# A transformer stack on one core: the last part of two of four groups in chunks of two batches, with new SiLU buffers and a new order of all steps

### What does this kernel compute?

```
x = x + L0_xattn(_layernorm(x), ctx)     # auto-correlation attention: top delays, aggregation
x = x + L0_ffn(_layernorm(x))            # 2 layers: rotary local attention + gated feed-forward
x = x + L1_xattn(_layernorm(x), ctx)     # below
x = x + L1_ffn(_layernorm(x))            # below

# L1_xattn(char, sub)
scores  = (Q_char @ K_sub^T) * scale;  char2sub = softmax(scores)  @ V_sub
scores2 = (Q_sub @ K_char^T) * scale;  sub2char = interp(softmax(scores2) @ V_char)
gate = sigmoid([char2sub, sub2char] @ Wg^T + bg)
out  = gate * char2sub + (1 - gate) * sub2char

# L1_ffn(x)
h = bit_linear(x, w1)          # act_quant of x per token, w1 ternary
h = depthwise_conv1d(h)        # 3 taps along the tokens
h = silu(h)
out = bit_linear(h, w2)        # act_quant of h per token, w2 ternary
```

### Which lines change?

The last part of groups 2 and 3 is done in two chunks of two batches; groups 0 and 1 keep one chunk of four. Every step of the last part up to `hc`, and `ffn`, takes the chunk's number, its instructions cover the chunk's batches, and its semaphore counts follow the new list. `sil`, and the quantised values written over it, now lie in the batch's own `gated` buffer, so the wait of `h` for `hq` two batches earlier is gone. Each chunk's result is stored by itself. The next group's context is loaded once `qs`, `ks` and `vs` have read it, where before it was behind `g`. ORDER is new from end to end, with other places for the steps of all groups. The diff, cut to its core (the other steps of the last part are rewritten in the same manner):

```diff
+CHUNKS = {g: ((0, 2), (2, 4)) if g in (2, 3) else ((0, NB),) for g in range(NG)}
...
-    gu.3.1.1.0 gu.3.1.1.1 gu.3.1.1.2 h.2.0 h.2.1 hq.2.0 hqT.2.0 hq.2.1 down.3.1.0 hqT.2.1 h.2.2 h.2.3 hq.2.2 hqT.2.2
-    hq.2.3 down.3.1.1 hqT.2.3 ffn.2 vs.3 ks.3 qs.3 z_moments.3 zn.3 zT.3 qc.3 kc.3 s1.3 s2.3 p1.3 p2.3 vc.3 p1T.3
-    c2s.3 a.3 s2c.3 g.3 mix.3 mixT.3 quant.3 dT.3 hc.3.0 hc.3.1 hc.3.2 hc.3.3 h.3.0 h.3.1 hq.3.0 hqT.3.0 hq.3.1
-    hqT.3.1 h.3.2 h.3.3 hq.3.2 hqT.3.2 hq.3.3 hqT.3.3 ffn.3
...
+    z_moments.3.0 hc.2.1.3 qs.3.1 down.3.1.1 h.2.0 zn.3.0 h.2.1 z_moments.3.1 zT.3.0 qc.3.0 kc.3.0 hq.2.0 hqT.2.0
+    zn.3.1 hq.2.1 h.2.2 hqT.2.1 h.2.3 hq.2.2 zT.3.1 s1.3.0 qc.3.1 hqT.2.2 hq.2.3 kc.3.1 s2.3.0 s1.3.1 p1.3.0 s2.3.1
+    p2.3.0 vc.3.0 p1T.3.0 p1.3.1 p2.3.1 vc.3.1 ffn.2.0 hqT.2.3 p1T.3.1 c2s.3.0 a.3.0 c2s.3.1 a.3.1 s2c.3.0 ffn.2.1
+    s2c.3.1 g.3.0 mix.3.0 g.3.1 mix.3.1 mixT.3.0 mixT.3.1 quant.3.0 quant.3.1 dT.3.0 hc.3.0.0 dT.3.1 hc.3.1.0
+    hc.3.0.1 hc.3.0.2 hc.3.0.3 hc.3.1.1 hc.3.1.2 h.3.0 h.3.1 hq.3.0 hc.3.1.3 hqT.3.0 hq.3.1 h.3.2 hqT.3.1 h.3.3
+    hq.3.2 hqT.3.2 hq.3.3 ffn.3.0 hqT.3.3 ffn.3.1
...
+def batches_of(g, c):
+
+    return range(*CHUNKS[g][c])
...
-        gated = sb("gated", [128, 5 * 512])
+        gated = sb("gated", [128, NB, 5, 128])
         attn = sb("attn", [128, 3 * NB * S + 3 * 512])
         qcT, kcT, vc, aT = (within(cross, 512 * n, [128, NB, 128]) for n in range(4))
-        c2sT, s2cT, gt = (within(gated, 512 * n, [128, NB, 128]) for n in range(3))
-        mix = within(gated, 3 * 512, [128, 2, NB, 128])
+        c2sT, s2cT, gt, diff, summed = (gated[:, :, n, :] for n in range(5))
+        yq, yd = c2sT, s2cT
+        sil = gated[:, :, 0:4, :].rearrange("p b a t -> p b (a t)")
...
-        sil = within(cross, 0, [128, 2, DHID])
-        silq = within(cross, 1024, [128, 2, DHID])
...
-            def next_last_context(g):
-                if g + 1 < NG:
-                    banks.wait_read(sp, g, "g")
+            def next_last_context(g, c):
+                if g + 1 < NG and [n for h, n in steps_of("qs") if h == g][-1] == c:
+                    for n in range(len(CHUNKS[g])):
+                        for name in ("vs", "ks", "qs"):
+                            banks.wait_read(sp, g, (name, n))
                     load_context(g + 1, ctxF, ctxF_loaded)
 
-            def store(g):
-                banks.wait_read(sp, g, "ffn")
-                x3_stored.raised_by(sp.dma_start(
-                    bass.AP(out.tensor, g * (NB * T * D), [[D, T], [T * D, NB], [1, D]]), x3[:, :, :]))
+            def store(g, c):
+                a, b = CHUNKS[g][c]
+                banks.wait_read(sp, g, ("ffn", c))
+                x3_stored[a].raised_by(sp.dma_start(
+                    bass.AP(out.tensor, (NB * g + a) * (T * D), [[D, T], [T * D, b - a], [1, D]]), x3[:, a:b, :]))
...
+            def last_moments(g, name, c, src):
+                moments(g, lambda b: src[:, b, :], fsteps, fstats, fmeanvar, fvareps, fvar_ready, batches_of(g, c))
+
+            def z_moments(g, c):
+                for pair in range(PAIRS):
+                    if CHUNKS[g][c][0] <= 2 * pair < CHUNKS[g][c][1]:
+                        banks.wait_read(dve, g, ("down", LAYERS - 1, pair))
+                last_moments(g, "z_moments", c, x2)
...
-            def mixed(g):
-
-                banks.wait_filled(dve, g, "mixT")
-                x3_stored.wait(dve, g - 1, 1)
-                ins = dve.tensor_tensor(x3[:, :, :].rearrange("p b d -> p (b d)"), banks.of(g, "mixT")[:, :],
-                                        x2[:, :, :].rearrange("p b d -> p (b d)"), ALU.add)
-                banks.frees(g, "mixT", ins)
-                banks.wait_read(dve, g, "mixT")
-                moments(g, lambda b: x3[:, b, :], fsteps, fstats, fmeanvar, fvareps, fvar_ready)
+            def mixed(g, c):
+
+                a, b = CHUNKS[g][c]
+                banks.wait_filled(dve, g, ("mixT", c))
+                for n, (p, q) in enumerate(CHUNKS[g - 1] if g else ()):
+                    if p < b and a < q:
+                        x3_stored[p].wait(dve, g - 1, n)
+                ins = dve.tensor_tensor(x3[:, a:b, :].rearrange("p b d -> p (b d)"),
+                                        banks.of(g, ("mixT", c))[:, 0:(b - a) * 128],
+                                        x2[:, a:b, :].rearrange("p b d -> p (b d)"), ALU.add)
+                banks.frees(g, ("mixT", c), ins)
+                banks.wait_read(dve, g, ("mixT", c))
+                last_moments(g, "mixT", c, x3)
...
-            def convolved(g, a):
-                centre_ready.wait(dve, g, a + 1)
-                u = banks.of(g, ("hc", a))[:, :].rearrange("p (b t) -> p b t", b=NB)
-                after, before = hconv[:, a, :, 1:T], hconv[:, a, :, 0:T - 1]
-                fsteps.link(dve, dve.scalar_tensor_tensor(after, u[:, :, 0:T - 1], taps[:, a, 0:1], after,
+            def convolved(g, c, k):
+                a, b = CHUNKS[g][c]
+                centre_ready.wait(dve, g, ("hc", c, k))
+                u = banks.of(g, ("hc", c, k))[:, 0:(b - a) * 128].rearrange("p (b t) -> p b t", b=b - a)
+                after, before = hconv[:, k, a:b, 1:T], hconv[:, k, a:b, 0:T - 1]
+                fsteps.link(dve, dve.scalar_tensor_tensor(after, u[:, :, 0:T - 1], taps[:, k, 0:1], after,
                                                             ALU.mult, ALU.add))
-                ins = dve.scalar_tensor_tensor(before, u[:, :, 1:T], taps[:, a, 2:3], before, ALU.mult, ALU.add)
-                banks.frees(g, ("hc", a), ins)
+                ins = dve.scalar_tensor_tensor(before, u[:, :, 1:T], taps[:, k, 2:3], before, ALU.mult, ALU.add)
+                banks.frees(g, ("hc", c, k), ins)
...
-                fsteps.link(dve, dve.tensor_reduce(am[:, 0, :], sil[:, p, :], AX.X, ALU.max,
+                fsteps.link(dve, dve.tensor_reduce(am[:, 0, :], sil[:, b, :], AX.X, ALU.max,
                                                      apply_absolute_value=True))
                 token_scales(g, am)
                 fsteps.link(dve, dve.tensor_scalar(am[:, 3, :], am[:, 0, :], qscale[:, 4:5], None, ALU.mult))
-                fsteps.link(dve, dve.tensor_scalar(silq[:, p, :], sil[:, p, :], am[:, 1, :], MAGIC,
+                fsteps.link(dve, dve.tensor_scalar(sil[:, b, :], sil[:, b, :], am[:, 1, :], MAGIC,
                                                      ALU.mult, ALU.add))
-                silq_ready.raised_by(dve.tensor_scalar(silb[:, p, :], silq[:, p, :], MAGIC, 127.0,
+                silq_ready.raised_by(dve.tensor_scalar(silb[:, b % 2, :], sil[:, b, :], MAGIC, 127.0,
...
-            def shifted_copy(g, name, dst, bias, cols=512, scale=1.0):
-                banks.wait_filled(act, g, name)
-                ins = act.activation(dst.rearrange("p b t -> p (b t)"), banks.of(g, name)[:, 0:cols], ACT.Identity,
-                                     bias=bias, scale=scale)
-                banks.frees(g, name, ins)
...
+            def shifted_copy(name, dst, bias, keys=128, scale=1.0):
+
+                def copy_chunk(g, c):
+                    a, b = CHUNKS[g][c]
+                    banks.wait_filled(act, g, (name, c))
+                    u = banks.of(g, (name, c))[:, 0:(b - a) * keys].rearrange("p (b t) -> p b t", b=b - a)
+                    banks.frees(g, (name, c), act.activation(dst[:, a:b, :], u, ACT.Identity, bias=bias, scale=scale))
+                return copy_chunk
...
-                if b >= 2:
-                    silq_ready.wait(act, g, b - 1)
-                ins = act.activation(sil[:, b % 2, :], banks.of(g, ("h", b))[:, :], ACT.Silu)
-                banks.frees(g, ("h", b), ins)
-
-            def flat(t):
-                return t[:, :, :].rearrange("p b t -> p (b t)")
+                banks.frees(g, ("h", b), act.activation(sil[:, b, :], banks.of(g, ("h", b))[:, :], ACT.Silu))
...
+            def token_features(name, n):
+
+                def feature(g, c):
+                    a, b = CHUNKS[g][c]
+                    whole(g, banks, (name, c), [(cw[:, n, :], znT[:, a:b, :].rearrange("p b t -> p (b t)"))],
+                          cols=(b - a) * 128, read=[("zT", c)])
+                return feature
...
+            def expanded(g, c, k):
+
+                a, b = CHUNKS[g][c]
+                whole(g, banks, ("hc", c, k), [(q1T[:, 128 * k:128 * k + 128], ydT[:, a:b, :].rearrange("p b t -> p (b t)"))],
+                      cols=(b - a) * 128, read=[("dT", c)])
```

More of the change, by code:

```diff
@@ L156 @@
[L156 to L170, removed]
@@ L176 @@
[L176 to L180, removed]
@@ L191 @@
[L191 to L195, removed]
@@ L206 @@
[L206 to L209, removed]
-    o.3.4 qc.2 rot.3.7.0 kc.2 sm.3.6.0 rot.3.7.1 s1.2 s2.2 nm.3.5.1 wo.3.4 pT.3.5.0 tq.3.7 p1.2 tk.3.7 p2.2 pT.3.5.1
@@ new lines @@
+    yT.0.1.0 pT.0.3.0 nm.0.3.1 rot.1.1.0 pT.0.3.1 pk.0.4 pq.0.4 rot.1.1.1 tq.1.1 o.0.3 tk.1.1 sm.1.0.0 pq.0.5
```

(177 more changed lines are left out.)

254 lines of the change are left out of this document (124 added, 130 removed).

### What did one profiled run look like?

The page is one execution under the profiler, slowest core; times in us unless marked ns, Lnnn a source line. Parts: engine busy times, 40 slices in busy tenths (PEclk is TensorE's granted clock), DMA queues, the critical chain, the costliest instruction groups (busy, mean ns, idle before and its releaser), DMA issues.

```text
span 563.5 us, 10211 instructions
## 1 busy us (share of the span) xinstructions
PE 481.0 (85%) x3348; PEld 355.2 (63%) x3348; DVE 449.8 (80%) x1250; ACT 376.4 (67%) x1037; POOL 277.3 (49%) x246
## 2 busy tenths in 40 slices
PE   1773889899999999999999999999999997687243
PEld 1773446676686778687656867776766775554122
DVE  3574799988998998889899999899989859732573
ACT  0020378888779969888879799789789866333042
POOL 2000579677788875667766347864545350000000
PEclk9995799999999999999999999999999999676665
DMA  8602200000100000000000000000000000000000
GB/s 236 260 1 62 70 2 2 1 8 5 31 1 2 2 1 2 2 1 11 2 1 1 2 20 0 3 12 1 2 1 19 2 13 0 1 19 0 2 0 19
DMA packets 9524, 11.58 MB, mean 21 GB/s; under 512 B 460, under 2 KB 8193, under 8 KB 9345
## 3 DMA queue, kind: packets, MB, share of 16 engines
q1 hardware_dynamic: 9473, 10.93, 6.3%
HBM read 9.86 MB, written 1.06 MB: 19 GB/s over the span
## 4 chain that ended last, share of the span: by engine, by line
PE 65%; DVE 20%; ACT 6%; issue 4%; DMA 2%; SPq 1%; POOL 1%; POOLq 0%; DVEq 0%
PE bank L1363 21%; PE bank L1355 13%; PE bank L1372 10%; PE bank L1419 5%; PE bank L1437 5%; PE bank L1468 5%; PE bank L1415 2%; DMA scales<-in_rows_dram 1%; DVE ssq L946 1%; SPq L603 1%; DVE nmax L979 1%; DVE zn L904 1%; DVE t_cos L965 1%; DVE amax L1114 1%; DVE t_sin L968 1%
## 5 line engine op out<-in xcount | busy, mean ns | idle before, releaser
L709 POOL TENSOR_TENSOR rnorm<-ssqc,minus_half 128x8 f32<-128x8 f32 x64 | 105.0, 1645 | 30.8 <-DVE ssqc L951 30.6
L1363 PE MATMUL bank<-late_weights,yT 128*128 128x512 f32 x192 | 99.4, 616 | 2.2 <-ACT yT L1168 2.0
L1195 ACT ACTIVATE prob<-bank,nmax 128x128 f32<-128x128 f32 x256 | 91.0, 381 | 8.6 <-DVE nmax L979 8.5
L720 POOL TENSOR_TENSOR qk<-t_cos,rnorm 128x512 f32<-128x512 f32 x64 | 66.7, 1042 | 49.5 <-issue 31.3
L730 POOL TENSOR_TENSOR prob<-prob,rinv 128x512 f32<-128x512 f32 x64 | 67.5, 1060 | 31.6 <-DVE rinv L987 31.6
L1195 ACT ACTIVATION_READ_ACCUMULATOR prob<-bank,nmax 128x1 f32 x256 | 56.4, 220 | 0.0
L1180 ACT ACTIVATE sq<-bank 128x512 f32<-128x512 f32 x64 | 38.9, 615 | 14.8 <-PE bank L1363 14.3
L979 DVE TENSOR_REDUCE nmax<-bank 128x4 f32<-128x512 f32 x64 | 43.2, 679 | 6.6 <-PE bank L1419 6.3
L946 DVE TENSOR_REDUCE ssq<-sq 128x8 f32<-128x512 f32 x64 | 43.1, 674 | 5.5 <-ACT sq L1180 5.4
L973 DVE TENSOR_TENSOR t_cos<-t_cos,t_sin 128x512 f32<-128x512 f32 x64 | 45.2, 707 | 2.2
L1468 PE MATMUL bank<-zT,w1g 128*128 128x256 f32 (+1 forms) x192 | 45.6, 380 | 0.0
(11 more groups left out here) (205 smaller groups left out, 1057.4 us busy)
## 6 DMA issues: line engine op xcount, KB each, us to landing
late_weights<-in_weights_dram SPq DMA_DIRECT2D x1, 2944.0 KB
x<-in_x_dram SPq DMA_DIRECT2D x4, 256.0 KB, 3.1
out_dram<-x SPq DMA_DIRECT2D x4, 256.0 KB, 2.3
t_cos<-in_weights_dram SPq DMA_DIRECT2D x1, 682.0 KB, 9.9
prob<-in_ctx_dram SPq DMA_DIRECT2D x1, 616.0 KB
ctxT<-in_ctxT_dram SPq DMA_DIRECT2D x4, 154.0 KB, 2.9
ctxF<-in_ctxT_dram SPq DMA_DIRECT2D x4, 154.0 KB, 2.9
hank<-delay_weights SPq DMA_DIRECT2D x4, 154.0 KB
```

The lines of the kernel that those rows point to most:

```text
L709: rnorm_ready.raised_by(pool.tensor_tensor(rnorm[:, p, heads], ssqc[:, p, heads], minus_half[:, 0:HEADS], ALU.pow))
L720: qk_ready.raised_by(pool.tensor_tensor(qk[:, p, part, :].rearrange("p (h d) -> p h d", h=HEADS), t_cos[:, p, part, :].rearrange("p (h d) ...
L1195: ins = act.activation(prob[:, p, s, h, :], banks.of(g, ("sim", i, s))[:, h * 128:h * 128 + 128], ACT.Exp, bias=nmax[:, p, HALF * s + h:HA ...
L1363: ins = pe.matmul(bk.of(g, name)[0:rows, 0:cols], lhsT, rhs, start=(n == 0), stop=(n == len(pairs) - 1))
```

### What were the times without the change?

| | before |
|---|---|
| median of 3 runs, us | 561.89 |
| profiled execution, us | 565.32 |
| its span, us | 563.5 |
| mean granted clock | 0.926 |
| PE busy, us | 481.0 (85%) |
| DVE busy, us | 449.8 (80%) |
| ACT busy, us | 376.4 (67%) |
| POOL busy, us | 277.3 (49%) |

### What did the forecast say?

TensorE was taken as the limit up to 440 us, and a serial chain of waiting steps at the end. Gains of 11, 6 and 3 us make 20, less 4 for split instructions: 16 us off, 546 us, range 537 to 556.

### What happened to the run time?

The kernel now needs 3.5% less time.

| | before | after |
|---|---|---|
| median, us | 561.95 (4 runs, 561.7 to 563.53) | 542.25 (4 runs, 541.28 to 543.64) |
| span of the profiled execution, us | 563.5 | 539.3 |
| mean granted clock | 0.926 | 0.953 |
| PE busy, us | 481.0 | 473.8 |
| DVE busy, us | 449.8 | 457.8 |

The ratio is 0.9646 (95% interval 0.9615 to 0.9676): 19.7 us less. The forecast was 546, range 537 to 556. 2.6 us of the 24.2 passed before the kernel's first group: the delay weights are on DVE at 46.44 us before and at 43.87 us after, from the same instructions, with the loads arriving earlier.

What follows compares the result with a forecast made beforehand.

Steps and rivals of the forecast that it cites:

- The sum's gains: Fourth group's last part: 11 us from moved first steps, 6 from chunk overlap and 3 in the SiLU steps, 20 us.
- Its cost: Split instructions of two groups, run twice at nearly full fixed cost: 2 us in the tail and 2 before it.
- no engine is short of time at the end and each step waits for the one before it: From 496.4 to 563.5 us the fourth group's last part runs alone as one chain, PE busy 34.5 of 67 us.
- The 11 us for putting the fourth group's first steps between the third's last SiLU steps: Between 492.0 and 508.0 us: those 16 us mostly disappear, less some 4 us of DVE work delaying the third group.
- The 6 us of overlap between 508 and 543 us: PE busy 17.7 and DVE 16.1 of 35 us, nearly always alternating; two chunks could save up to half, 6 us taken.
- the 3 us in the SiLU steps: DVE idles 2.19 us for the third batch; own buffers and the first chunk starting before the second's taps save 3 us.
- A buffer for each batch: In the SiLU steps, named with the first chunk's earlier start as what brings the 3 us.
- The 4 us for split instructions, 2 at the end and 2 before it: Moments, small scalings and copies of two groups run twice at nearly full fixed cost, by estimate.
- the sentence on the other side: New program order opens gaps of 5% in the 340 us with PE 98% busy, so 17 us come back.
- The 17 us loss that a rewritten order could cause where PE is full: Gaps of 5% in the 340 us with PE 98% busy, from the new order of the whole program.
- the strongest way to the other side: Those 17 us, with half the tail's gain lost to the low clock, end at 573 us; slower had chance 0.06.

### Why was the prediction right?

The forecast was 546 us (537 to 556), faster; the kernel took 542.25 us where it had taken 561.95, ratio 0.9646 (0.9615 to 0.9676).

The main cause is that the fourth group's last part no longer runs as a chain by itself. With the groups split into chunks in their old places the kernel took 549.96 us: 12.8 us less than the 562.73 us of the same code without the split. With the new order of everything behind the last `wo` step on top of that it took 537.21 us, another 12.8 us less. The new order of the 465 us ahead then lost 5.0 us, which gives the 542.25. Each figure is the difference to the kernel before it in this row, so that they add up proves nothing, and the two equal halves depend on the order of adding: with the fourth group's first steps lifted and no split the kernel took 554.84 us, 7.9 us less, and the split with the rest of the new order behind the last `wo` step gave the other 17.6. This suggests that split and order help each other; as this lift is only a part of that new order, it is not shown.

The sum's gains were 20 us and measured 25.5. Its cost was 4 us and measured 5.0, but from another source than it named, and that these two sizes nearly agree is luck.

- **That no engine is short of time at the end and each step waits for the one before it held.** From the fourth group's first softmax sum to the end DVE was busy 25.8 of 55.5 us before and 30.5 of 41.8 us after. The work grew by 4.7 us (1.2 us of it the third group's last sums, which now stand behind that point) and the stretch shrank by 13.7.
- **The 11 us for putting the fourth group's first steps between the third's last SiLU steps were nearly right in size, less so in cause.** From the last `wo` step to that first softmax sum it went from 43.7 to 30.9 us, 12.8 less. But the order was not alone in it. With the steps lifted and no split the stretch was 36.9 us; with the split and no lift, 42.0; with the split and the whole new order behind the last `wo` step, 31.1. Chunks let the first two batches' moments and projections start behind the first down step. After the change the first chunk's moments are on DVE 2.0 us ahead of the sum behind the second down step:

```profile
482.88 0.47 DVE L912 BATCH_NORM_STATS2 fstats<-x 128x6 f32<-128x128 f32 x2
...
484.83 0.42 DVE L1052 TENSOR_TENSOR x<-bank,xs 128x256 f32<-128x256 f32 x1
```

- **The 6 us of overlap between 508 and 543 us were too small; the 3 us in the SiLU steps were about right in size.** From the first softmax sum to the end the time fell by 13.7 us where I took 9. The split in its old places alone gave 9.8 of it (54.3 to 44.5 us), with DVE's idle 2.19 us in the SiLU steps still there. The new order behind the last `wo` step gave 2.7 more, and the idle was gone. The other 1.2 us lie between the profiled executions of the kernel before and of the same code without the split (55.5 and 54.3), whose medians agree.
- **A buffer for each batch was the wrong reason for the SiLU steps' part.** With the buffers and the earlier load of the context, and nothing else, the kernel took 562.73 us, beside 562.76 before, and DVE's idle 2.19 us ahead of the third batch's maximum was still there. TensorE's list had the third batch's transposes behind the second batch's quantised ones; the new list puts them ahead, and after the change, and with the new list without any split too, that maximum waits for nothing. The old wait for the first batch's quantised values would not have held it there either: they are done at 526.2 us, and the third SiLU starts at 528.3. The buffers do one other thing. In the kernel before, SiLU values lay where `qcT` and `kcT` of the next group are written, so the lift needs them elsewhere. That is read from the code; the lift with the old buffers was not tried, since it would not be free of races.
- **The 4 us for split instructions, 2 at the end and 2 before it, failed as a reason and fitted as a number by luck.** The split made DVE busy 3.5 us more in the last stretch, and the stretch fell all the same. Ahead of the last `wo` step the split cost nothing: 417.9 us with it, 419.0 without, from the delay weights on. What did cost there was the new order, which I had only in the sentence on the other side, as 17 us: that stretch was 422.7 us with the new list and 418.2 with the old one under the same split. PE's busy time, 400.9 against 396.0 us, does not explain it: the second trace has 2,908 products for 2,937 weight loads, so some 29 products are missing from it, by my estimate 3.9 us at its mean of 0.136 us. What is left is about 1 us more work and 3.5 us more idle. Which steps' places did it was not tried, and the cause stays open.
- **The clock gave a part that the sum did not have.** In the stretch from the first softmax sum the mean granted clock was 0.59 before and 0.72 after, so more of it ran at 2.4 GHz and less at 1.2. With the lift and no split that stretch was 2.3 us shorter than in the same code with the old list (52.0 and 54.3 us), at a clock of 0.66 and 0.61, although the third group's last products and sums had moved into it. 1.8 of the 2.3 us are in the fourth group's four gate products, which stand in the same place of the list in both. The first row is of the kernel before (3.75 us with the old list and no split too), the second of the one with the lift:

```profile
517.30 3.75 PE L1363 MATMUL bank<-gated,late_weights 128*128 128x512 f32 x4 [0.82 <-issue]
```

```profile
509.45 1.96 PE L1407 MATMUL bank<-gated,late_weights 128*128 128x512 f32 x4 [0.82 <-issue]
```

The Trainium skill, "TensorE: Matmul & The Clock Gate", Part 1, says that the throttled state is the default and that activity releases it. This case's rows agree: the clock is 0.98 where PE is busy 95% of the time, and 0.59 where it is busy 46%.

The 17 us loss that a rewritten order could cause where PE is full, named as the strongest way to the other side, did happen in kind, at under a third of the size, and did not turn the sign. With the new order and no split at all, where whole steps stood at the later chunks' places, the kernel took 565.47 us, ratio 1.0055 (1.0029 to 1.0082): there it did.

### What carries over to other kernels?

When the last piece of work runs behind an otherwise full kernel, look at the busy share of every engine in that stretch: where all are near half, split the piece so that its parts can overlap, and move its first steps among the last steps of the piece ahead; here the split gave 12.8 us of 562 and the new order on top of it another 12.8, while a lift without the split gave 7.9. Splitting the piece before the last one gave 1.8 us by the medians, which is within the noise; that this is because it had other work beside it was not shown by itself. Price a new order ahead of the point where the engines stop being full by itself, apart from the one behind it, since here it cost 5 us of the gain.
